# A graph layer on one core: the first unit's products ahead of the second group's transposes, and the first group normalised in two halves

## The chip, the cores and the metric

The kernel runs on one core of a Trainium2 chip. The metric is the device time of one execution in microseconds, lower is better. The numbers of the trace come from one profiled execution; its times count from the start of its span.

## The reference

```
h   = relu(layernorm(x))                 # x: 8192 x 128, normalised over the 128 columns
out = x + 0.9 * (adj @ h) + 0.1 * h0     # adj: 8192 x 8192, h0: 8192 x 128, all float32
```

The product with `adj` is nearly all of the work: 256 MiB of `adj` pass through the core once, while `x`, `h0` and the output are 4 MiB each.

## The kernel before

The host gives `adj` transposed and in blocks. A block is 512 rows of the output (there are 16), and it is summed over 16 units; a unit is four tiles of 128 nodes, so one unit of one block is a load of 1 MiB (`adj_sb`, a ring of 8 places). `x` comes in 8 groups of 8 tiles; a group holds the nodes of two units, so units 0 and 1 need the normalised tiles of group 0, units 2 and 3 those of group 1, and so on. All 64 tiles of the normalised `x` stay in the core's memory for all blocks.

**A float32 product without and with a split.** TensorE takes a tile of `h` as the stationary operand and a 128x512 tile of `adj` as the moving one. The trace shows a plain float32 product as two MATMUL records, called passes below. From unit 10 of the first block on (`FIRST = 10`), three tiles of an even unit and two of an odd one are instead split into leading and trailing parts: ScalarE writes `a1_sb` (line 342), VectorE writes `a2_sb` and `d_sb` (lines 454 and 455), and TensorE then has three shorter products for such a tile (lines 214, 218 and 228). The rest are plain products (line 237). In the first block units 0 to 9 are wholly plain (line 258), since VectorE and ScalarE are then busy with the normalisation.

**How a group is normalised.** TensorE turns the eight tiles of a group of `x` (`turn`, line 198) and writes them to `rows` in PSUM, which holds two groups. A semaphore `rows_ready` is raised after each four tiles. VectorE takes eight `bn_stats` (line 381), then a chain of eleven small operations, with ScalarE's square root (line 289) in the middle, from `gap` (line 385) to `shift` (line 409). ScalarE then writes the eight tiles of `h` with one Relu each (line 300) and raises `h_ready` by one for each. A later copy on ScalarE (line 305) and two operations on VectorE (`trailing_h`, lines 417 and 418) split the tiles of `h` which need it; VectorE does those of group g-1 after its normalisation of group g. After the last `trailing_h`, for group 7, VectorE starts on unit 10 with line 454.

**What sets the order.** Each engine runs its instructions in the order in which its block of the program writes them, and engines meet only at semaphores. TensorE's order in the first block is turn 0, turn 1, unit 0, turn 2, unit 1, turn 3, unit 2 and so on to turn 7, unit 6, and then units 7 to 9. `turn(g)` from g = 2 on waits until group g-2 has been normalised, as it writes over its rows. From group 4 on ScalarE's `normalise(g)` also waits for units to be used (line 319), since `early_h` is a ring of four groups: for group 7 that wait is for eight units, thus for the end of unit 7. The loads are issued by SyncE in the order x 0 (two halves), adj 0, x 1, adj 1, x 2, x 3, adj 2, x 4, adj 3 and on; a unit from the ninth on is loaded once the one in its place is used.

Of the kernel before, what the change touches and what calls it, by code (L numbers as in the profile page):

```python
# [29 lines left out]
EPS = 1e-05  # L30
# [14 lines left out]
def gnn_layer(nc, adj_t, x_t, h_t, out_t):  # L45
# [18 lines left out]
    with ExitStack() as ctx:  # L64
# [124 lines left out]
        def _(pe):  # L189
# [60 lines left out]
            turn(1)  # L250
            for u in range(UNITS):
                if 2 <= u + 1 < GROUPS:
                    turn(u + 1)
                if u < FIRST:
# [5 lines left out]
                    mm.then_inc(unit_used, 1)  # L260
                else:
# [23 lines left out]
        def _(act):  # L285

            def deviation(g):
                act.wait_ge(var_ready, g + 1)
                nc.scalar.activation(std[:, :], var[:, :], ACT.Sqrt).then_inc(std_ready, 1)

            def normalise(g):
                act.wait_ge(scale_ready, g + 1)
                for k in range(TILES_G):
# [14 lines left out]

            deviation(0)
            normalise(0)  # L310
            with act.Fori(1, EARLY) as g:
                deviation(g)
                leading_h(g - 1)
                normalise(g)
            with act.Fori(EARLY, GROUPS) as g:
                deviation(g)
# [3 lines left out]
                normalise(g)  # L320
# [51 lines left out]
        def _(dve):  # L372
            dve.sem_inc(a1_free, SLOTS)

            def normalisation(g):

                STEPS = 6
                for k in range(TILES_G):
# [5 lines left out]
                dve.wait_ge(ln_step, g * STEPS + 1)  # L384
                nc.vector.tensor_tensor(gap[:, :], stats[:, :, 1], stats[:, :, 4], ALU.subtract)
                nc.vector.tensor_tensor(spread[:, :], stats[:, :, 2], stats[:, :, 5], ALU.add)
                nc.vector.tensor_tensor(mean2[:, :], stats[:, :, 1], stats[:, :, 4],
                                        ALU.add).then_inc(ln_step, 1)
                dve.wait_ge(ln_step, g * STEPS + 2)
                nc.vector.tensor_scalar(within[:, :], spread[:, :], 1.0 / F, EPS, ALU.mult, ALU.add)  # L390
                nc.vector.scalar_tensor_tensor(gap2[:, :], gap[:, :], 0.25, gap[:, :],
                                               ALU.mult, ALU.mult).then_inc(ln_step, 1)
                dve.wait_ge(ln_step, g * STEPS + 3)
                nc.vector.tensor_tensor(var[:, :], within[:, :], gap2[:, :], ALU.add).then_inc(var_ready, 1)
                dve.wait_ge(std_ready, g + 1)
                nc.vector.reciprocal(rough[:, :], std[:, :]).then_inc(ln_step, 1)

                dve.wait_ge(ln_step, g * STEPS + 4)
# [23 lines left out]
            with dve.Fori(1, GROUPS) as g:  # L422
                normalisation(g)
                trailing_h(g - 1)
# [77 lines left out]
```

## Time and profile before

| | |
|---|---|
| time, median of 3 runs (lowest to highest) | 812.54 us (812.37 to 812.6) |
| span of the profiled execution | 810.3 us |
| TensorE matmul busy | 792.4 us (98%) |
| VectorE busy | 763.9 us (94%) |
| ScalarE busy | 359.0 us (44%) |
| granted TensorE clock, by the page | full speed in every slice |
| DMA | 347 GB/s over the span |
| chain that ended last | TensorE 72%, VectorE 16%, issue 7%, ScalarE 3%, DMA 1% |

The span runs from the first to the last instruction of the profiled execution and is the time that the profile gives of it; it stands 2.2 us below the median of the timed runs, which also hold what lies around the first and the last instruction. A busy share is an average over the span: here the first 59 us are one stage (loading, normalising and the plain units of the first block), and the rest is another, in which one unit follows another in the same pattern. What a change in the first stage is worth has to be read from the waits in that stage.

### The profile page before, as it was taken

To read this page: it belongs to the slowest core of one execution; us is meant where nothing else is said; L and a number is where in the kernel's file an instruction comes from. 1 tells how busy PE (TensorE), PEld (TensorE's weight loads), DVE (VectorE), ACT (ScalarE), POOL (GpSimd) and SP (SyncE) were. 2 spreads that over 40 slices of the span, in tenths; PEclk is the share of its full clock that TensorE was granted. 3 is DMA by queue.
4 is the path that set the end of the run, shared out by engine and by line. 5 is a ranking of instruction groups with operands and counts; after the bars stand their busy time and mean duration, and the time that the engine had idled before them with its cause. 6 is when DMAs were issued, how large, how long until landed. Compare 5 with 4: busy or idle time off the path is not lost.

```text
span 810.3 us, 8943 instructions
## 1 busy us (share of the span) xinstructions
PE 792.4 (98%) x2725; PEld 507.9 (63%) x2725; DVE 763.9 (94%) x706; ACT 359.0 (44%) x357; POOL 7.9 (1%) x14
## 2 busy tenths in 40 slices
PE   5999999999999999999999999999999999999998
PEld 3446666666666666666666666666666666666665
DVE  5879999999999999999999999999999999999996
ACT  4764444443444444444444444434344344344442
POOL 0110000000000000000000000000000000000000
PEclk9999999999999999999999999999999999999999
DMA  8999999999999999999999999999999999999980
GB/s 344 420 385 341 365 349 336 379 347 362 355 343 358 355 362 347 361 351 343 374 342 370 347 344 369 348 356 356 354 352 353 363 343 369 347 342 374 347 312 14
DMA packets 42923, 281.18 MB, mean 347 GB/s; under 512 B 4768, under 2 KB 4768, under 8 KB 10272
## 3 DMA queue, kind: packets, MB, share of 16 engines
q1 hardware_dynamic: 40608, 276.84, 91.0%
q10 hardware_dynamic: 2304, 4.20, 1.3%
q8 instruction: 6, 0.10, 0.0%
q14 instruction: 5, 0.04, 0.0%
HBM read 276.82 MB, written 4.19 MB: 347 GB/s over the span
## 4 chain that ended last, share of the span: by engine, by line
PE 72%; DVE 16%; issue 7%; ACT 3%; DMA 1%; DVEq 1%; ACTq 0%; SPq 0%
PE large L237 30%; PE large L228 14%; PE small L214 13%; PE small L218 13%; DVE d_sb L455 7%; DVE a_sb L454 6%; ACT a_sb L342 3%; PE large L258 1%; DVE base_sb L435 1%; DMA x_sb<-x_t 1%; DVE stats L381 1%; PE rows L198 0%; ACT plain_h L300 0%; DVEq L381 0%; ACT early_h L300 0%
## 5 line engine op out<-in xcount | busy, mean ns | idle before, releaser
L342 ACT ACTIVATE a_sb<-adj_sb 128x1536 fp32r<-128x1536 f32 x245 | 311.8, 1273 | 418.9 <-PE large L228 418.9
L454 DVE TENSOR_TENSOR a_sb<-adj_sb,a_sb 128x1536 fp32r<-128x1536 f32 x245 | 364.7, 1489 | 22.7 <-ACT a_sb L342 22.6
L455 DVE SCALAR_TENSOR_TENSOR d_sb<-a_sb,adj_sb 128x1536 fp32r<-128x1536 f32 x245 | 364.6, 1488 | 0.0
L237 PE MATMUL large<-adj_sb,plain_h 128*128 128x512 f32 x738 | 356.5, 592 | 0.0
L214 PE MATMUL small<-a_sb,h_sb 128*128 128x512 f32 x613 | 280.1, 554 | 0.0
L214 PEld LDWEIGHTS small<-a_sb,h_sb 128*128 128x128 f32 x613 | 116.0, 189 | 122.6 <-issue 88.2
L237 PEld LDWEIGHTS large<-adj_sb,plain_h 128*128 128x128 f32 x738 | 139.0, 188 | 79.8 <-issue 59.6
L228 PE MATMUL large<-d_sb,e_sb 128*128 128x512 f32 x613 | 182.5, 395 | 3.6 <-DVE d_sb L455 3.6
L218 PE MATMUL small<-a_sb,h_sb 128*128 128x512 f32 x613 | 181.5, 393 | 0.0
L228 PEld LDWEIGHTS large<-d_sb,e_sb 128*128 128x128 f32 x613 | 113.8, 188 | 35.9 <-DVE d_sb L455 10.5
L218 PEld LDWEIGHTS small<-a_sb,h_sb 128*128 128x128 f32 x613 | 115.0, 188 | 27.3
L258 PE MATMUL large<-adj_sb,early_h 128*128 128x512 f32 x50 | 24.0, 613 | 0.0
L198 PE MATMUL rows<-identity,x_sb 128*128 128x128 f32 x64 | 10.5, 313 | 11.1 <-DMA x_sb<-x_t 8.4
L381 DVE BATCH_NORM_STATS2 stats<-rows 128x6 f32 (+1 forms) x64 | 13.5, 282 | 8.0 <-PE rows L198 8.0
L300 ACT ACTIVATE early_h<-rows,shift,rstd (+1 forms) x40 | 15.8, 461 | 5.8 <-DVE shift L409 4.9
L198 PEld LDWEIGHTS rows<-identity,x_sb 128*128 128x128 f32 x64 | 8.4, 160 | 15.8 <-issue 10.2
L258 PEld LDWEIGHTS large<-adj_sb,early_h 128*128 128x128 f32 x50 | 9.4, 201 | 9.2 <-issue 8.2
L258 PE MATMUL large<-adj_sb,plain_h 128*128 128x512 f32 x30 | 14.5, 592 | 0.0
L435 DVE TENSOR_TENSOR base_sb<-base_sb,small_sb 128x512 f32<-128x512 f32 x16 | 10.9, 684 | 3.1 <-ACT small_sb L326 3.1
L326 ACT ACTIVATE small_sb<-small 128x512 f32<-128x512 f32 x16 | 9.3, 582 | 6.0 <-PE small L218 6.0
L429 DVE SCALAR_TENSOR_TENSOR base_sb<-base_sb,x_sb 128x512 f32<-128x512 f32 x16 | 11.0, 686 | 0.0
L444 DVE TENSOR_TENSOR out_sb<-out_sb,base_sb 128x512 f32<-128x512 f32 x15 | 10.4, 691 | 0.5
(29 smaller groups left out, 73.3 us busy)
## 6 DMA issues: line engine op xcount, KB each, us to landing
adj_sb<-adj_t SPq DMA_DIRECT2D x255, 1024.0 KB, 4.8
base_sb<-h_t SPq DMA_DIRECT2D x16, 256.0 KB, 4.9
out_t<-out_sb ACTq DMA_DIRECT2D x16, 256.0 KB, 3.2
x_sb<-x_t SPq DMA_DIRECT2D x7, 512.0 KB, 13.5
adj_sb<-adj_t SPq DMA_DIRECT2D x2, 512.0 KB, 5.0
x_sb<-x_t SPq DMA_DIRECT2D x2, 256.0 KB, 3.2
```

What stands on the lines that cost most here:

```text
L198: mm = nc.tensor.transpose(rows[:, g % 2 * TILES_G + k, :], x_sb[:, g * TILES_G + k, :], identity[:, :])
L214: nc.tensor.matmul(small[:, odd, :], h1_sb[:, PART0[u] + k, :], a1_sb[:, s, k, :], start=(first and k == 0), stop=False)
L218: mm = nc.tensor.matmul(small[:, odd, :], h2_sb[:, PART0[u] + k, :], a2_sb[:, s, k, :], start=False, stop=(last and k == n - 1))
L228: mm = nc.tensor.matmul(large[:, odd, :], e_sb[:, PART0[u] + k, :], d_sb[:, s, k, :], start=False, stop=(last and k == n - 1))
L237: mm = nc.tensor.matmul(large[:, odd, :], stationary(u, k), adj_sb[:, u % RING, k, :], start=(u == 0 and k == k0), stop=False)
L258: mm = nc.tensor.matmul(large[:, 0, :], stationary(u, k), adj_sb[:, u % RING, k, :], start=(u == 0 and k == 0), stop=False)
L300: nc.scalar.activation(tile, rows[:, bass.ds(g % 2 * TILES_G + k, 1), :], ACT.Relu, scale=rstd[:, k:k + 1], bias=shift[:, k:k + 1]).then_i ...
L342: nc.scalar.activation(a1_sb[:, s, 0:n, :], adj_sb[:, u % RING, 0:n, :], ACT.Copy, scale=BELOW).then_inc(a1_ready, 1)
L381: last = nc.vector.bn_stats(stats[:, k, :], rows[:, bass.ds(g % 2 * TILES_G + k, 1), :])
L435: nc.vector.tensor_tensor(base_sb[:, :], base_sb[:, :], small_sb[:, :], ALU.add).then_inc(partly_summed, 1)
L454: nc.vector.tensor_tensor(a2_sb[:, s, 0:n, :], a, a1, ALU.subtract).then_inc(a2_ready, 1)
L455: nc.vector.scalar_tensor_tensor(d_sb[:, s, 0:n, :], a1, 1.0 + 1.0 / HALF, a, ALU.mult, ALU.subtract).then_inc(d_ready, 1)
```

## The change

TensorE's order and the first group's normalisation are altered; what is computed stays. `turn(1)` no longer stands ahead of unit 0 but behind it, and each later `turn(u + 1)` stands behind the products of unit u instead of ahead of them. The normalisation of group 0 is written as two parts of four tiles each: VectorE does the statistics and the whole chain of small operations for tiles 0 to 3, then the same for tiles 4 to 7; ScalarE likewise does a square root and four Relus, twice. The counts on which the later groups wait are raised by one to allow for the extra part.

```diff
--- before.py
+++ after.py
@@ -247,10 +247,7 @@
 
             pe.wait_ge(identity_ready, 1)
             turn(0)
-            turn(1)
             for u in range(UNITS):
-                if 2 <= u + 1 < GROUPS:
-                    turn(u + 1)
                 if u < FIRST:
                     pe.wait_ge(adj_loaded[u % RING], 16 * (u // RING + 1))
                     for k in range(TILES_U):
@@ -258,6 +255,8 @@
                         mm = nc.tensor.matmul(large[:, 0, :], stationary(u, k), adj_sb[:, u % RING, k, :],
                                               start=(u == 0 and k == 0), stop=False)
                     mm.then_inc(unit_used, 1)
+                    if u + 1 < GROUPS:
+                        turn(u + 1)
                 else:
                     if u % len(SPLIT) == 0:
                         pe.wait_ge(h_split, u // len(SPLIT) + 1)
@@ -284,13 +283,13 @@
         @block.scalar
         def _(act):
 
-            def deviation(g):
-                act.wait_ge(var_ready, g + 1)
-                nc.scalar.activation(std[:, :], var[:, :], ACT.Sqrt).then_inc(std_ready, 1)
-
-            def normalise(g):
-                act.wait_ge(scale_ready, g + 1)
-                for k in range(TILES_G):
+            def deviation(n, k0=0, k1=TILES_G):
+                act.wait_ge(var_ready, n + 1)
+                nc.scalar.activation(std[:, k0:k1], var[:, k0:k1], ACT.Sqrt).then_inc(std_ready, 1)
+
+            def normalise(g, n, tiles=range(TILES_G)):
+                act.wait_ge(scale_ready, n + 1)
+                for k in tiles:
                     j, t = k // TILES_U, k % TILES_U
                     if t < SPLIT[j]:
                         tile = early_h[:, bass.ds(g % EARLY * SPLIT_G + sum(SPLIT[:j]) + t, 1), :]
@@ -306,18 +305,20 @@
                                      early_h[:, bass.ds(g % EARLY * SPLIT_G, SPLIT_G), :], ACT.Copy,
                                      scale=BELOW / HALF).then_inc(h1_ready, 1)
 
-            deviation(0)
-            normalise(0)
+            deviation(0, 0, BT)
+            normalise(0, 0, range(BT))
+            deviation(1, BT, TILES_G)
+            normalise(0, 1, range(BT, TILES_G))
             with act.Fori(1, EARLY) as g:
-                deviation(g)
+                deviation(g + 1)
                 leading_h(g - 1)
-                normalise(g)
+                normalise(g, g + 1)
             with act.Fori(EARLY, GROUPS) as g:
-                deviation(g)
+                deviation(g + 1)
                 leading_h(g - 1)
 
                 act.wait_ge(unit_used, (g - EARLY + 1) * len(SPLIT))
-                normalise(g)
+                normalise(g, g + 1)
             leading_h(GROUPS - 1)
 
             def copy_small(i, odd):
@@ -372,41 +373,43 @@
         def _(dve):
             dve.sem_inc(a1_free, SLOTS)
 
-            def normalisation(g):
+            def normalisation(g, n, k0=0, k1=TILES_G):
 
                 STEPS = 6
-                for k in range(TILES_G):
+                for k in range(k0, k1):
                     if k % BT == 0:
                         dve.wait_ge(rows_ready, g * (TILES_G // BT) + (k // BT + 1))
                     last = nc.vector.bn_stats(stats[:, k, :], rows[:, bass.ds(g % 2 * TILES_G + k, 1), :])
                 last.then_inc(ln_step, 1)
 
-                dve.wait_ge(ln_step, g * STEPS + 1)
-                nc.vector.tensor_tensor(gap[:, :], stats[:, :, 1], stats[:, :, 4], ALU.subtract)
-                nc.vector.tensor_tensor(spread[:, :], stats[:, :, 2], stats[:, :, 5], ALU.add)
+                dve.wait_ge(ln_step, n * STEPS + 1)
+                nc.vector.tensor_tensor(gap[:, k0:k1], stats[:, k0:k1, 1], stats[:, k0:k1, 4], ALU.subtract)
+                nc.vector.tensor_tensor(spread[:, k0:k1], stats[:, k0:k1, 2], stats[:, k0:k1, 5], ALU.add)
...
                 if not isinstance(g, int):
                     dve.wait_ge(h_ready, g * TILES_G)
-                nc.vector.scalar_tensor_tensor(rstd[:, :], error[:, :], 1.5, rough[:, :],
+                nc.vector.scalar_tensor_tensor(rstd[:, k0:k1], error[:, k0:k1], 1.5, rough[:, k0:k1],
                                                ALU.add, ALU.mult).then_inc(rstd_ready, 1)
-                dve.wait_ge(rstd_ready, g + 1)
-                nc.vector.scalar_tensor_tensor(shift[:, :], mean2[:, :], -0.5, rstd[:, :],
+                dve.wait_ge(rstd_ready, n + 1)
+                nc.vector.scalar_tensor_tensor(shift[:, k0:k1], mean2[:, k0:k1], -0.5, rstd[:, k0:k1],
                                                ALU.mult, ALU.mult).then_inc(scale_ready, 1)
 
             def trailing_h(g):
@@ -418,9 +421,10 @@
                 nc.vector.scalar_tensor_tensor(e_sb[:, part, :], h1, -(HALF + 1.0), h,
                                                ALU.mult, ALU.add).then_inc(e_ready, 1)
 
-            normalisation(0)
+            normalisation(0, 0, 0, BT)
+            normalisation(0, 1, BT, TILES_G)
             with dve.Fori(1, GROUPS) as g:
-                normalisation(g)
+                normalisation(g, g + 1)
                 trailing_h(g - 1)
             trailing_h(GROUPS - 1)
 
```

TensorE, the start of its program, before (`rows` are the turned tiles of `x`, `large` the sum in PSUM that the products go to):

```order
L198 MATMUL rows<-identity,x_sb 128x128 [waits x_loaded0]
L198 MATMUL rows<-identity,x_sb 128x128 x3
L198 MATMUL rows<-identity,x_sb 128x128 [waits x_loaded1]
L198 MATMUL rows<-identity,x_sb 128x128 x7
L258 MATMUL large<-adj_sb,early_h 128x512 [waits h_ready,adj_loaded0]
L258 MATMUL large<-adj_sb,early_h 128x512 [waits h_ready] x2
L258 MATMUL large<-adj_sb,plain_h 128x512 [waits h_ready]
L198 MATMUL rows<-identity,x_sb 128x128 [waits h_ready,x_loaded2]
L198 MATMUL rows<-identity,x_sb 128x128 x7
```

The same place of the changed kernel:

```order
L198 MATMUL rows<-identity,x_sb 128x128 [waits x_loaded0]
L198 MATMUL rows<-identity,x_sb 128x128 x3
L255 MATMUL large<-adj_sb,early_h 128x512 [waits h_ready,adj_loaded0]
L255 MATMUL large<-adj_sb,early_h 128x512 [waits h_ready] x2
L255 MATMUL large<-adj_sb,plain_h 128x512 [waits h_ready]
L198 MATMUL rows<-identity,x_sb 128x128 [waits x_loaded1]
L198 MATMUL rows<-identity,x_sb 128x128 x7
L255 MATMUL large<-adj_sb,early_h 128x512 [waits h_ready,adj_loaded1]
L255 MATMUL large<-adj_sb,early_h 128x512 [waits h_ready]
```

The eight transposes that wait for `x_loaded1` moved from ahead of the four products of unit 0 to behind them. Nothing was added or taken away on TensorE.

VectorE, the start of its program, before (`stats` are the statistics of a tile, eight columns are eight tiles):

```order
L381 BN_STATS stats<-rows 128x6 [waits rows_ready]
L381 BN_STATS stats<-rows 128x6 x3
L381 BN_STATS stats<-rows 128x6 [waits rows_ready]
L381 BN_STATS stats<-rows 128x6 x3
L385 TENSOR_TENSOR gap<-stats 128x8 [waits ln_step]
L386 TENSOR_TENSOR spread<-stats 128x8
```

And in the changed kernel, where the second wait for `rows_ready` comes only behind the whole chain of the first four tiles:

```order
L382 BN_STATS stats<-rows 128x6 [waits rows_ready]
L382 BN_STATS stats<-rows 128x6 x3
L386 TENSOR_TENSOR gap<-stats 128x4 [waits ln_step]
L387 TENSOR_TENSOR spread<-stats 128x4
L388 TENSOR_TENSOR mean<-stats 128x4
L391 TENSOR_SCALAR within<-spread 128x4 [waits ln_step]
L392 SCALAR_TENSOR_TENSOR gap<-gap 128x4
L395 TENSOR_TENSOR var<-within,gap 128x4 [waits ln_step]
```

The four `bn_stats` of tiles 4 to 7 moved behind `shift` of tiles 0 to 3, and a second chain of eleven small operations follows them; from group 1 on VectorE's instructions are those of before.

## Rows read from the trace of the kernel before

**Rows 1.** Waits, 70 to 810 us: engine and line, releaser, total us, times, longest.

```profile
ACT a_sb L342 <- PE large L228: 409.8, 239, 2.1
...
PE large L228 <- DVE d_sb L455: 3.2, 15, 0.2
```

**Rows 2.** Waits, 0 to 70 us.

```profile
PE rows L198 <- DMA x_sb<-x_t: 8.4, 3, 4.6
DVE stats L381 <- PE rows L198: 8.0, 3, 4.7
...
PE rows L198 <- ACT plain_h L300: 2.7, 3, 1.2
```

**Rows 3.** Chain of waits, 0 to 60 us: start, us, what.

```profile
2.12 8.46 DMA x_sb<-x_t
...
10.62 1.97 PE rows L198 x8
12.59 4.33 PE large L258 x8
16.92 0.45 PE rows L198 x4
...
41.51 1.06 PE rows L198 x8
...
56.68 2.20 DVE d_sb L455
```

**Rows 4.** Timeline, DMA issues, 0 to 12 us: start, us, issue.

```profile
1.66 0.42 SPq L140 DMA_DIRECT2D adj_sb<-adj_t  x1
...
5.09 0.77 SPq L140 DMA_DIRECT2D adj_sb<-adj_t  x1
```

**Rows 5.** DMA issues of 1.5 to 2 us: count, size, us to landing.

```profile
adj_sb<-adj_t SPq DMA_DIRECT2D x1, 1024.0 KB, 7.7
```

**Rows 6.** DMA issues of 5 to 5.8 us.

```profile
adj_sb<-adj_t SPq DMA_DIRECT2D x1, 1024.0 KB, 13.0
```

**Rows 7.** Timeline, VectorE: start, us, operation, [idle before].

```profile
4.74 0.89 DVE L381 BATCH_NORM_STATS2 stats<-rows 128x6 f32<-128x128 f32 x4 [4.74 <-PE rows L198]
...
6.95 0.17 DVE L385 TENSOR_TENSOR gap<-stats 128x8 f32<-128x8 f32 x1
...
8.87 0.17 DVE L409 SCALAR_TENSOR_TENSOR shift<-mean,rstd 128x8 f32<-128x8 f32 x1
11.95 1.69 DVE L381 BATCH_NORM_STATS2 stats<-rows 128x6 f32 x8 [2.92 <-PE rows L198]
...
17.57 1.68 DVE L381 BATCH_NORM_STATS2 stats<-rows 128x6 f32 x8
...
43.48 0.17 DVE L409 SCALAR_TENSOR_TENSOR shift<-mean,rstd 128x8 f32<-128x8 f32 x1
...
45.28 1.67 DVE L381 BATCH_NORM_STATS2 stats<-rows 128x6 f32 x8
...
49.01 0.17 DVE L409 SCALAR_TENSOR_TENSOR shift<-mean,rstd 128x8 f32<-128x8 f32 x1
```

**Rows 8.** Timeline, ScalarE.

```profile
9.07 1.16 ACT L300 ACTIVATE early_h<-rows,shift,rstd 128x128 f32<-128x128 f32 x3 [1.07 <-DVE shift L409]
...
44.00 1.16 ACT L300 ACTIVATE early_h<-rows,shift,rstd  x3 [0.63 <-DVE shift L409]
...
49.75 0.46 ACT L300 ACTIVATE early_h<-rows,shift,rstd  x1 [0.84 <-PE large L258]
```

**Rows 9.** Timeline, weight loads of TensorE, 10 to 17 us.

```profile
13.24 0.34 PEld L258 LDWEIGHTS large<-adj_sb,early_h 128*128 128x128 f32 x1 [0.52 <-issue]
14.09 0.28 PEld L258 LDWEIGHTS large<-adj_sb,early_h 128*128 128x128 f32 x1 [0.52 <-issue]
14.61 0.19 PEld L258 LDWEIGHTS large<-adj_sb,early_h 128*128 128x128 f32 x1 [0.24 <-issue]
15.04 0.19 PEld L258 LDWEIGHTS large<-adj_sb,early_h 128*128 128x128 f32 x1 [0.24 <-issue]
```

More of the change, by code:

```diff
@@ L388, in normalisation @@
+                nc.vector.tensor_tensor(spread[:, k0:k1], stats[:, k0:k1, 2], stats[:, k0:k1, 5], ALU.add)
+                nc.vector.tensor_tensor(mean2[:, k0:k1], stats[:, k0:k1, 1], stats[:, k0:k1, 4],
                                         ALU.add).then_inc(ln_step, 1)
-                dve.wait_ge(ln_step, g * STEPS + 2)
-                nc.vector.tensor_scalar(within[:, :], spread[:, :], 1.0 / F, EPS, ALU.mult, ALU.add)
-                nc.vector.scalar_tensor_tensor(gap2[:, :], gap[:, :], 0.25, gap[:, :],
+                dve.wait_ge(ln_step, n * STEPS + 2)
@@ L392, in normalisation @@
+                nc.vector.tensor_scalar(within[:, k0:k1], spread[:, k0:k1], 1.0 / F, EPS, ALU.mult, ALU.add)
+                nc.vector.scalar_tensor_tensor(gap2[:, k0:k1], gap[:, k0:k1], 0.25, gap[:, k0:k1],
                                                ALU.mult, ALU.mult).then_inc(ln_step, 1)
-                dve.wait_ge(ln_step, g * STEPS + 3)
-                nc.vector.tensor_tensor(var[:, :], within[:, :], gap2[:, :], ALU.add).then_inc(var_ready, 1)
-                dve.wait_ge(std_ready, g + 1)
@@ L396, in normalisation @@
-                nc.vector.reciprocal(rough[:, :], std[:, :]).then_inc(ln_step, 1)
-                dve.wait_ge(ln_step, g * STEPS + 4)
-                nc.vector.tensor_tensor(square[:, :], rough[:, :], rough[:, :], ALU.mult).then_inc(ln_step, 1)
-                dve.wait_ge(ln_step, g * STEPS + 5)
-                nc.vector.scalar_tensor_tensor(error[:, :], square[:, :], -0.5, var[:, :],
+                dve.wait_ge(ln_step, n * STEPS + 3)
+                nc.vector.tensor_tensor(var[:, k0:k1], within[:, k0:k1], gap2[:, k0:k1],
+                                        ALU.add).then_inc(var_ready, 1)
@@ new lines, in normalisation @@
+                dve.wait_ge(std_ready, n + 1)
+                nc.vector.reciprocal(rough[:, k0:k1], std[:, k0:k1]).then_inc(ln_step, 1)
+                dve.wait_ge(ln_step, n * STEPS + 4)
+                nc.vector.tensor_tensor(square[:, k0:k1], rough[:, k0:k1], rough[:, k0:k1],
+                                        ALU.mult).then_inc(ln_step, 1)
+                dve.wait_ge(ln_step, n * STEPS + 5)
+                nc.vector.scalar_tensor_tensor(error[:, k0:k1], square[:, k0:k1], -0.5, var[:, k0:k1],
@@ L402, in normalisation @@
                                                ALU.mult, ALU.mult).then_inc(ln_step, 1)
-                dve.wait_ge(ln_step, g * STEPS + 6)
+                dve.wait_ge(ln_step, n * STEPS + 6)
                 if not isinstance(g, int):
                     dve.wait_ge(h_ready, g * TILES_G)
-                nc.vector.scalar_tensor_tensor(rstd[:, :], error[:, :], 1.5, rough[:, :],
+                nc.vector.scalar_tensor_tensor(rstd[:, k0:k1], error[:, k0:k1], 1.5, rough[:, k0:k1],
                                                ALU.add, ALU.mult).then_inc(rstd_ready, 1)
-                dve.wait_ge(rstd_ready, g + 1)
```

1 line of the change is left out of this document (removed).

## The prediction

> **What bounds the kernel now.** I read the waits by stage first, as the page's shares mix two stages. After 70 us TensorE is the bound: ScalarE waits for it 239 times, 409.8 us in all, and TensorE waits for VectorE only 15 times, 3.2 us in all [rows 1]. The change touches none of that stage, so it can only move the moment at which the stage begins. That moment is in the chain of waits: VectorE's first `d_sb` ends at 56.68 + 2.20 = 58.88 us, and from there TensorE runs [rows 3]. So the question is what sets VectorE's 58.88.
>
> Before it, the chain starts with a transfer of `x` that ends at 2.12 + 8.46 = 10.6 us, goes over the turning of group 1 on TensorE from 10.62 and unit 0's products to 16.92, and then turns to VectorE [rows 3]. VectorE starts the statistics of group 1 at 11.95, of group 2 at 17.57 and of group 7 at 45.28 [rows 7]. The last five periods are (45.28 - 17.57) / 5 = 5.54 us each, and the first is 5.62. VectorE waits for turned rows three times, 8.0 us in all: 4.74 at the start, 2.92 ahead of group 1, and the rest inside group 0 [rows 2, 7]. After 11.95 it never waits for TensorE in a way that the table of waits lists. TensorE instead waits: three times for ScalarE's Relus, 2.7 us in all [rows 2]. Each group is a fixed pass through VectorE with ScalarE's answers in it, so the whole first stage hangs on one number: when the statistics of group 1 begin. What the page shows as a nearly full TensorE is no help there: early in the stage TensorE has work to spare, not time that sets the end.
>
> **The change, step by step.** Unit 0 now comes first, so I need its start. It wants the first Relus and `adj` unit 0. VectorE's first four statistics run 4.74 to 5.63; from the chain's first operation to the first Relu it takes 9.07 - 6.95 = 2.12 us [rows 7, 8]. Halved, the chain can start at about 5.67, so the first Relu starts at 7.8 and its tile is there some 0.46 us later, at 8.3 (0.46 is the length of the single Relu at 49.75 [rows 8]). `adj` unit 0 was issued at 1.66 and landed 7.7 us later, at 9.36 [rows 4, 5]. The transfer is later, so unit 0 starts at 9.4. Without the halves its first tile would come at 9.07 + 0.46 = 9.53: the halves buy under 0.2 us here.
>
> How long unit 0 takes hangs on TensorE's speed. It is four products, eight passes. In the profile the passes at 13.24 and after run at two rates: the weight loads, one at the start of each pass, stand 0.85 us apart (13.24 to 14.09), then 0.52, then 0.43 [rows 9]. So TensorE was at half rate (its 1.2 GHz level, though the page's clock row reads full speed) until part of the way through the pass at 14.09. With c at half rate, c/0.85 + (0.52 - c)/0.43 = 1 gives c = 0.18, a rise at 14.27, 3.65 us after TensorE took up work at 10.62. In the changed kernel it takes up work at 9.4, after an idle time that began at about 6 in both. If the rise comes 3.65 us later, 4.3 passes run at half rate and 3.7 at 0.43, 5.25 us together, and unit 0 ends at 14.65. In general its length is 3.44 us plus half the lag between start and rise.
>
> Then the eight transposes of group 1. `x` group 1 has long landed (10.6). From the end of unit 0's passes in the profile (14.61 + 5 x 0.43 = 16.76, five passes being left after the load at 14.61 by the spacing of 0.43) to the start of the statistics at 17.57 is 0.81 us [rows 7, 9]. So the statistics of group 1 start at 14.65 + 0.81 = 15.46 instead of 11.95: **3.51 us later**. VectorE is free by then: its second half of group 0 starts about 7.7, takes 0.89 for four statistics and 2.12 to the first Relu, about 10.8, and the four Relus end by 12.3. That is the price of eleven small operations and a square root more, and it lies wholly inside the new wait.
>
> What follows moves with VectorE. Two small stalls go. Group 2's statistics came 5.62 instead of 5.54 after group 1's, as TensorE turned group 2 only at 16.92 + 0.45 = 17.37 [rows 3, 7]; now it does so about 1 us ahead of need (unit 1 from 15.7 for 3.44 us, turned by 19.8, needed at 21.0): 0.08 gained. And ScalarE's Relus of group 7 waited for unit 7: `shift` to Relu was 44.00 - 43.48 = 0.52 in group 6 and 49.75 - 49.01 = 0.74 in group 7 [rows 7, 8], so 0.22 is given back. Unit 7 is no later relative to them: turning group 7 waits for Relus that came before 41.51 [rows 3], now about 45.0; with 1.06 for the transposes and 3.44 for unit 7 that makes 49.5, where the Relus of group 7 are due at 49.01 + 0.52 + 3.4 = 52.9. The other turns have over 1 us of slack by the same reckoning. Unit 2, due at about 20.3, needs its `adj`, which landed at 5.09 + 13.0 = 18.1 [rows 4, 6], and the loads are issued in the same order, so no transfer becomes late.
>
> Sum: 3.51 - 0.08 - 0.22 = **3.2 us later** for the first `d_sb`, 58.88 becomes 62.1, and the rest of the program runs from there as before. Against the profiled execution's own span of 810.3 that is 813.5; the timed runs' median of 812.54 stands 2.24 above it, so I forecast 812.54 + 3.2 = **815.8 us**.
>
> **Bounds of the unknown cost.** The trace doesn't show TensorE starting such a unit after a gap, so the lag is bounded from both sides. At no lag at all unit 0 takes 3.44 us, the statistics start at 13.65, and the loss is 1.7 - 0.3 = 1.4 us (813.9). At half rate throughout it takes 6.8 us and the turning is slow too; group 1 took 11.95 - 10.62 = 1.33 from its first transpose to the statistics [rows 3, 7], so 9.4 + 6.8 + 1.33 = 17.53, a loss of 5.3 us (817.8). I take the lag of the row. A landing of `adj` unit 0 that is 0.3 us off moves all of this by as much.
>
> **A rule weighed.** The trace shows the rise 3.65 us after the first transpose of group 1 but only 1.9 us after the first product of unit 0, which began 0.85 us ahead of the load at 13.24 [rows 3, 9]. It doesn't tell which of them TensorE's speed answered to. The Trainium skill (TensorE: Matmul & The Clock Gate, Part 4: PE-mode transpose) says that transposes do not count as activity for the clock in the way that products do. By that rule the lag is the 1.9 us, by the row's plain reading 3.65.
>
> **The rivals.**
> (a) The speed answers to products alone. Unit 0 then takes 3.44 + 0.94 = 4.4 us, the statistics start at 14.6, and the loss is 2.65 - 0.3 = 2.35 us: 814.9. For it: the idle of about 4.6 us before 10.62 and the transposes at half rate. Against: nothing in the trace excludes it.
> (b) The rise comes later or not within unit 0 (a rise at the same clock time as before, 14.27, would be a lag of 4.9 and 816.4; up to the bound 817.8). Also in this case: in unit 10 TensorE now waits some 3 us more in pieces for VectorE, and could fall to half rate again, which at a lag of 3.65 costs 1.8 us.
> (c) Not slower, since TensorE is the bound of the first stage too. Then unit 0's work done early counts: the old order had turning and unit 0 done at 16.92, the new one at about 14.65 + 1.06 = 15.7, a gain of 1.2 us (811.3). It decides if VectorE has nothing queued when the rows of a group come. Against it: in the old order TensorE waits for Relus in three groups and VectorE's period is constant at 5.54 [rows 2, 7].
> (d) The order doesn't do what it says, because unit 0 is held by its transfer: if it landed only after 10.6, unit 0 and the turning would both be late by the difference, 1 us more for 1 us. The row says 9.36, and nothing ahead of it in the queue changes.
>
> **How the numbers follow.** Forecast (a lag near the row's, 815.3 to 816.7): 0.50. (a), 814.4 to 815.2: 0.17. (b) and (d), 816.7 to 818 or more: 0.16. A lag near zero, about 814: 0.09. (c), 811 to 812.5: 0.08, of which 0.03 gains more than 0.2%. 0.2% is 1.6 us, about what a measurement of this kernel can tell from no change; so slower is everything above 814.2: the first three with 0.83 and a third of the lag near zero, 0.86; same 0.11, faster 0.03. The range for 8 in 10 is 813.8 to 817.8, from the bound of no lag to the bound of half rate throughout.
>
> **What would show it.** Right: statistics of group 1 at 15 to 16 us with an idle of 4 to 5 us before them that TensorE's `rows` ended; the periods after at 5.54; first `d_sb` ending near 62; no stage after that of another length. Unit 0's weight loads would show the lag: spacing 0.85 until about 13.1. Wrong: statistics of group 1 before 13.5; a `d_sb` below 60; or a new wait of TensorE on `adj` in units 1 to 5.

## The result and the profile after

The changed kernel takes 815.99 us in the median of five executions (815.56 to 818.02), the kernel before 812.54 (812.19 to 812.82). The medians are 3.4 us apart. The ratio of the two kernels is 1.0053 with a 95% interval of 1.0041 to 1.0065, which is 3.3 to 5.3 us: slower, by 0.5%. The profiled execution of the changed kernel has a span of 813.8 us against 810.3, 3.5 us more, and took 815.56.

The place is the one named. The chain of waits of the changed kernel, from 0 to 70 us (start, us, what):

```profile
1.65 7.56 DMA adj_sb<-adj_t
9.26 5.77 PE large L255 x8
15.03 0.45 PE rows L198 x4
...
58.46 1.67 DVE a_sb L458
60.13 2.20 DVE d_sb L459
```

It begins with `adj` unit 0 now (it lands at 9.2) instead of `x` group 1, then unit 0's eight passes take 5.77 us in the chain, and only behind them, at 15.03, come the transposes of group 1, which stood at 10.62 in [rows 3]. The first `d_sb` ends at 62.33 instead of 58.88, 3.45 us later.

VectorE's timeline (the columns of [rows 7], which these lines answer to):

```profile
7.50 0.88 DVE L382 BATCH_NORM_STATS2 stats<-rows 128x6 f32<-128x128 f32 x4
...
15.69 1.68 DVE L382 BATCH_NORM_STATS2 stats<-rows 128x6 f32 x8 [5.25 <-PE rows L198]
...
21.25 1.67 DVE L382 BATCH_NORM_STATS2 stats<-rows 128x6 f32 x8
...
48.94 1.67 DVE L382 BATCH_NORM_STATS2 stats<-rows 128x6 f32 x8
...
60.05 2.27 DVE L459 SCALAR_TENSOR_TENSOR d_sb<-a_sb,adj_sb 128x1536 fp32r<-128x1536 f32 x1
```

The second half of group 0 starts at 7.50 and is long done when VectorE stands idle for 5.25 us, which TensorE's `rows` end. The statistics of group 1 start at 15.69, 3.74 us later than in [rows 7]. From 21.25 to 48.94 are five periods of 5.54 us, as before.

The weight loads of unit 0 on TensorE, which answer to [rows 9]:

```profile
10.28 0.34 PEld L255 LDWEIGHTS large<-adj_sb,early_h 128*128 128x128 f32 x1 [0.52 <-issue]
11.13 0.34 PEld L255 LDWEIGHTS large<-adj_sb,early_h 128*128 128x128 f32 x1 [0.52 <-issue]
11.98 0.34 PEld L255 LDWEIGHTS large<-adj_sb,early_h 128*128 128x128 f32 x1 [0.52 <-ACT plain_h L299]
12.84 0.34 PEld L255 LDWEIGHTS large<-adj_sb,early_h 128*128 128x128 f32 x1 [0.52 <-issue]
13.59 0.19 PEld L255 LDWEIGHTS large<-adj_sb,plain_h 128*128 128x128 f32 x1 [0.41 <-issue]
14.02 0.19 PEld L255 LDWEIGHTS large<-adj_sb,plain_h 128*128 128x128 f32 x1 [0.24 <-issue]
```

The transposes of group 1 behind unit 0, in TensorE's timeline:

```profile
14.87 1.04 PE L198 MATMUL rows<-identity,x_sb 128*128 128x128 f32 x8
```

Spacings of 0.85, 0.85, 0.86, 0.75, 0.43. The first pass started at 9.43 (10.28 less 0.85), and by the same sum as in the prediction the rise to full rate comes 0.65 us into the stretch at 12.84, at 13.5. From 9.43 to 14.87 the eight passes take 5.44 us.

The waits from 0 to 70 us, which answer to [rows 2]:

```profile
DVE stats L382 <- PE rows L198: 9.9, 2, 5.3
...
PE large L255 <- DMA adj_sb<-adj_t: 3.8, 1, 3.8
...
PE rows L198 <- ACT plain_h L299: 3.2, 3, 1.2
...
PE large L228 <- DVE d_sb L459: 1.2, 1, 1.2
...
PE small L218 <- DVE a_sb L458: 0.9, 1, 0.9
PE small L214 <- ACT a_sb L343: 0.9, 1, 0.9
```

VectorE's wait for rows has grown from 8.0 to 9.9 us in total, with the longest one 5.3. TensorE has three new waits of 0.9, 0.9 and 1.2 us in unit 10: it arrives there early, with nothing to do until VectorE has finished group 7. After 70 us nothing is new (these answer to [rows 1]):

```profile
ACT a_sb L343 <- PE large L228: 413.3, 241, 2.4
...
PE large L228 <- DVE d_sb L459: 3.2, 15, 0.2
```

### The profile page after: what moved, and what is told of

Its sections match the earlier page's. It is cut to its first block, busy times and chain, and to the rows that moved or that the text cites. A ratio compares the mean times of both kernels' runs of the same rounds, so it can differ in the third digit from the quotient of the medians.

```text
span 813.8 us, 8955 instructions
## 1 busy us (share of the span) xinstructions
PE 793.4 (97%) x2725; PEld 507.4 (62%) x2725; DVE 765.3 (94%) x717; ACT 359.3 (44%) x358; POOL 8.0 (1%) x14
## 4 chain that ended last, share of the span: by engine, by line
PE 71%; DVE 17%; issue 7%; ACT 3%; DVEq 1%; DMA 1%; ACTq 0%; SPq 0%
PE large L237 30%; PE large L228 14%; PE small L214 13%; PE small L218 13%; DVE d_sb L459 7%; DVE a_sb L458 6%; ACT a_sb L343 3%; DVE stats L382 1%; DVE base_sb L439 1%; DMA adj_sb<-adj_t 1%; PE large L255 1%; DVEq L382 0%; DVE e_sb L421 0%; ACT std L288 0%; DVE rough L398 0%
## 5 line engine op out<-in xcount | busy, mean ns | idle before, releaser
L382 DVE BATCH_NORM_STATS2 stats<-rows 128x6 f32 (+1 forms) x64 | 13.5, 281 | 9.9 <-PE rows L198 9.9
L255 PE MATMUL large<-adj_sb,plain_h 128*128 128x512 f32 x30 | 14.5, 592 | 0.0
```

Of the source, the lines that this page charges most:

```text
L255: mm = nc.tensor.matmul(large[:, 0, :], stationary(u, k), adj_sb[:, u % RING, k, :], start=(u == 0 and k == 0), stop=False)
L382: last = nc.vector.bn_stats(stats[:, k, :], rows[:, bass.ds(g % 2 * TILES_G + k, 1), :])
```

## A theory and two rivals for the experiments

Theory: the end moves one for one with the start of group 1's statistics, which the new order puts behind unit 0, and unit 0 is long because TensorE comes to it from idle and works at half rate at first. First rival: the extra chain of small operations of the halved normalisation costs the time. Second rival: TensorE itself is the bound, and what is seen on VectorE is only a symptom. A further question came with the spread: the executions of the changed kernel lie over 2.5 us, those of before over 0.6 in the same comparison, and two of the five had a mean granted clock of 0.995 and 0.998.

## Experiment 1: the order alone

The kernel before with only TensorE's order changed.

```diff
             turn(0)
-            turn(1)
             for u in range(UNITS):
-                if 2 <= u + 1 < GROUPS:
-                    turn(u + 1)
...
                     mm.then_inc(unit_used, 1)
+                    if u + 1 < GROUPS:
+                        turn(u + 1)
```

> TensorE's order of the changed kernel with the first group still normalised in one piece. Theory (the loss is the late turning of group 1): unit 0's first tile of h comes at about 9.5 us instead of 7.8, but its adj lands at 9.3, so unit 0 starts at 9.5 instead of 9.3 and the statistics of group 1 at about 15.8; the time is that of the changed kernel within 0.3 us, about 816 us, 3.4 above before. Rival 1 (the extra chain of small operations on VectorE costs the time): about 812.6, as before. Rival 2 (the halves win back a part of what the order costs): 817 or more.

Measured: 817.39 us (815.82 to 818.66, six executions), ratio to before 1.0056 [1.0044, 1.0068]. The order alone brings the whole loss, so the first rival falls. The median is more than I expected by 1.4 us and stands where I had put the second rival of this experiment, that the halves win something back. Two things other than the halves are in it: the two executions with a granted clock of 1.000 took 815.82 and 815.88, while the others had 0.995 to 0.999 and belong at least in part to the second loss below; and the ratio is that of the changed kernel (1.0053) within the intervals. Whether the halves win back a few tenths is not shown. VectorE's timeline in its profile:

```profile
17.12 1.68 DVE L380 BATCH_NORM_STATS2 stats<-rows 128x6 f32 x8 [8.01 <-PE rows L198]
...
61.50 2.27 DVE L454 SCALAR_TENSOR_TENSOR d_sb<-a_sb,adj_sb 128x1536 fp32r<-128x1536 f32 x1
```

And the weight loads of unit 0 on TensorE:

```profile
14.15 0.33 PEld L255 LDWEIGHTS large<-adj_sb,plain_h 128*128 128x128 f32 x1 [0.52 <-issue]
15.00 0.33 PEld L255 LDWEIGHTS large<-adj_sb,plain_h 128*128 128x128 f32 x1 [0.52 <-issue]
```

Here the loads are 0.85 us apart up to the last pass of the unit but one: in this execution nearly all of unit 0 ran at half rate, and the statistics of group 1 start at 17.12. The first `d_sb` ends at 63.77, 4.9 us later than before. That is near the upper bound of the prediction, 17.53.

## Experiment 2: the halves alone

The changed kernel with TensorE's order of before (`turn(1)` ahead of unit 0, each later one ahead of its unit).

> The first group normalised in two halves, with TensorE's order of before. Theory: the second half's Relus end at about 12 us as before, ahead of unit 0, which starts behind the turning of group 1 at 12.4; no start moves, 812.5 us within 0.3. Rival 1 (the halves carry the cost): 815 to 816 us.

Measured: 812.38 us (811.2 to 812.71), ratio 1.0002 [0.9993, 1.0011]. Eleven more operations on VectorE and one more on ScalarE cost nothing that can be measured, as VectorE waits for group 1 anyway. The first rival falls here too. In the profiled execution (811.43 us) the statistics of group 1 start at 11.19, 0.76 earlier than before. That is not the halves: `x` of group 1 landed 7.7 us after its issue at 2.12 there, and 8.5 us after it before. So a single profile can stand 0.8 us off by a transfer alone.

## Experiments 3 and 4: TensorE kept at work ahead of unit 0

The changed kernel with work that nobody reads between the turning of group 0 and unit 0.

```diff
             turn(0)
+            for _ in range(2):                                   # experiment 3
+                nc.tensor.matmul(rows[:, TILES_G:TILES_G + BT, :], x_sb[:, 0, :], x_sb[:, 0:BT, :],
+                                 start=True, stop=True)
+            for k in range(14):                                  # experiment 4, instead of it
+                nc.tensor.transpose(rows[:, TILES_G + k % TILES_G, :], x_sb[:, k % TILES_G, :], identity[:, :])
```

> The changed kernel with two idle products (float32, 128x512, four passes, results overwritten unread) between the turning of group 0 and unit 0, so that TensorE works from 5.5 to about 9 us. Theory (unit 0's first passes run at half rate because TensorE comes from idle): the rise comes before or early in unit 0, whose eight passes take 3.4 to 4 us instead of 5.4; the statistics of group 1 start at 13.6 to 14.2 instead of 15.7 and the time is 1.5 to 2.1 us below the changed kernel, 814 to 814.5, with a smaller spread. Rival (half rate there does not depend on the work before): 816, or more if the idle products end after 9.3.

> As the last, but with fourteen transposes of 128x128 in place of the two idle products, about 3.4 us at half rate. Theory A (transposes raise the clock as products do): as with products, 814 to 814.5 us, unit 0 in 3.4 to 4 us. Theory B (transposes do not count): unit 0 still takes about 5.4 us, statistics of group 1 at 15.7, time 816 us.

Measured with products: 814.1 us (812.87 to 815.71, twelve executions), ratio 1.0026 [1.0018, 1.0035]. The time is as expected, the smaller spread did not come. In the profile of that kernel the loads of unit 0 are 0.43 us apart from the start:

```profile
8.91 0.30 PEld L257 LDWEIGHTS large<-adj_sb,early_h 128*128 128x128 f32 x2 [1.15 <-DMA adj_sb<-adj_t]
9.45 0.19 PEld L257 LDWEIGHTS large<-adj_sb,early_h 128*128 128x128 f32 x1 [0.24 <-ACT plain_h L301]
9.88 0.19 PEld L257 LDWEIGHTS large<-adj_sb,early_h 128*128 128x128 f32 x1 [0.24 <-issue]
```

VectorE's timeline of the same kernel:

```profile
13.27 1.68 DVE L384 BATCH_NORM_STATS2 stats<-rows 128x6 f32 x8 [2.78 <-PE rows L198]
```

The statistics of group 1 start at 13.27, the first `d_sb` ends at 59.93. So idle work on TensorE makes the kernel faster than the changed one, by the two ratios 1.0053 and 1.0026 some 2.2 us: about that much of the loss is the half rate of unit 0, and the rest is unit 0 itself standing ahead.

With transposes: 815.12 us (813.42 to 817.99), ratio 1.0029 [1.002, 1.0038]. That lies between the two theories and settles neither. But both kernels fall into groups by the granted clock. With products the six executions at 1.000 took 812.87 to 813.63 and the six at 0.998 and below took 814.58 to 815.71; with transposes four at 1.000 took 813.42 to 813.99 and seven at 0.998 and below took 814.92 to 817.99. The profile of the transposes was one of the second kind, and it shows where. Two stretches of it (PE busy, weight loads, VectorE, ScalarE, GpSimd, then the granted clock, DMA share and GB/s):

```profile
60.00:65.00 5.00, 4.00 (x8) 2.26 (x9) 4.81 (x4) 1.48 (x1) 0.48 (x1) 0.55 0.21 77
65.00:70.00 5.00, 5.00 (x14) 2.82 (x13) 3.29 (x3) 1.06 (x1) 0.00 (x0) 0.76 0.59 210
```

TensorE's timeline there:

```profile
59.95 1.19 PE L218 MATMUL small<-a_sb,h_sb 128*128 128x512 f32 x3 [0.92 <-DVE a_sb L460]
62.14 1.65 PE L228 MATMUL large<-d_sb,e_sb 128*128 128x512 f32 x3 [1.00 <-DVE d_sb L461]
63.58 3.62 PE L237 MATMUL large<-adj_sb,plain_h 128*128 128x512 f32 x4
```

The three passes at 59.95, between the second and the third wait, take 1.19 us where those of the changed kernel's profile at this place take 0.96, so the fall began there, behind two waits of 0.92. The granted clock is 0.55 and then 0.76, and TensorE's four passes at 63.58 take 3.62 us, where four such passes take 1.88 at full rate (the line at 53.48 in the last profile under experiments 5 and 6). Between the end of the first `d_sb` and the end of the span stand 754.1 us here against 751.4 before and 751.5 after the change. That is a second loss of some 2.7 us, which only some executions have.

## Experiments 5 and 6: the waits in unit 10 filled

The changed kernel again, and beside it the changed kernel with one idle product ahead of each of the three waits in unit 10.

```diff
+            def idle_product():
+                nc.tensor.matmul(rows[:, 0:BT, :], x_sb[:, 0, :], x_sb[:, 0:BT, :], start=True, stop=True)
...
+                if fill:                      # i == 0 and u == FIRST
+                    pe.wait_ge(h_ready, KT)
+                    idle_product()
                 pe.wait_ge(a1_ready, count)
...
+                if fill:
+                    idle_product()
                 pe.wait_ge(a2_ready, count)
...
+                if fill:
+                    idle_product()            # ahead of the wait for d_ready
```

> The changed kernel once more, on the same chip and beside the same runs of before as the next three. Theory: 3.4 us above before in the executions in which TensorE stays at full rate from 16 us on, and some 2 us more in those in which it falls to half rate in or behind its waits of 0.9, 0.9 and 1.2 us in unit 10 of the first block; so a spread of 2 us or more where before has about 1.

> The changed kernel with one idle product (two... four passes' worth at most, about 0.9 us, result unread) ahead of each of TensorE's three waits in unit 10 of the first block. Theory 1 (the upper executions are the half rate behind those waits): they disappear, all executions lie within 1 us or so (only unit 0's lag is left to vary), 3.2 to 4 above before. Theory 2 (the spread comes from unit 0's lag alone): spread as in the changed kernel. If the idle products delay the real ones, all executions are later by up to 0.5 us.

Measured: the changed kernel 816.29 us (815.03 to 817.76), ratio 1.0059 [1.0045, 1.0072]; its five executions were 815.03, 816.09 and 816.29 at a clock of 1.000, and 817.71 and 817.76 at 0.996 and 0.998. The filled kernel 816.51 (816.33 to 816.68), ratio 1.0056 [1.0043, 1.0070]: the upper group is gone, and the spread falls from 2.7 to 0.35 us. The median does not fall; it is 4.6 above before, where 3.2 to 4 was expected. In the profiled execution the reason is a long unit 0, whose eight passes took 6.2 us, so the statistics of group 1 began 4.5 us later than before; the idle products are not the reason there, as the stretches behind that start are as long as in the changed kernel to 0.2 us (the table below). For the other four executions it is not shown. VectorE's timeline of the filled kernel:

```profile
16.47 1.68 DVE L393 BATCH_NORM_STATS2 stats<-rows 128x6 f32 x8 [5.97 <-PE rows L198]
```

TensorE's timeline of it, at unit 10:

```profile
58.03 1.02 PE L210 MATMUL rows<-x_sb 128*128 128x512 f32 x2
...
59.92 1.02 PE L210 MATMUL rows<-x_sb 128*128 128x512 f32 x2
...
61.79 1.02 PE L210 MATMUL rows<-x_sb 128*128 128x512 f32 x2
63.18 0.98 PE L239 MATMUL large<-d_sb,e_sb 128*128 128x512 f32 x3 [0.37 <-DVE d_sb L470]
```

The idle products (line 210) fill the gaps but for 0.37 us, as much as the wait before the change. TensorE's timeline in the repetition of the changed kernel, at full rate before unit 10 and in it:

```profile
53.48 1.88 PE L255 MATMUL large<-adj_sb,early_h 128*128 128x512 f32 x4
...
62.92 0.96 PE L228 MATMUL large<-d_sb,e_sb 128*128 128x512 f32 x3 [1.22 <-DVE d_sb L459]
```

Over all experiments: of the 43 executions of kernels with the late turning and the open waits in unit 10 (the changed kernel 10, experiment 1 six, 3 twelve, 4 eleven, 7 four), 24 had a clock of 0.998 or below; of the 26 with the waits filled (experiments 6, 9 and 10) none had, nor had any of the 65 of the kernel before that ran beside the experiments. The mean clock is a sign and not a proof: one of six executions of experiment 11, which has no such waits, had 0.996 at 810.21 us, inside the range of the others.

## Experiment 7: a longer delay

The changed kernel with two idle products between unit 0 and `turn(1)`.

> The changed kernel with two more idle products (four passes, 1.7 us at full rate, up to 2.5 if the rise comes later) between unit 0 and the turning of group 1. Theory (the end moves one for one with the start of group 1's statistics): statistics at about 17.4 us, periods 5.54 behind them, time 1.7 us above the changed kernel, 5.2 above before. Rival (TensorE's delays are absorbed by slack elsewhere): less than 0.5 us above the changed kernel.

Measured: 819.29 us (818.47 to 820.62, four executions), ratio 1.0097 [1.0081, 1.0112], 3.0 above the changed kernel beside it where 1.7 was expected. All four executions had a clock of 0.996 to 0.998, and the profiled one lost 1.6 us behind the waits of unit 10; so the time holds two things at once and does not measure the delay. The idle products in the profile:

```profile
14.32 1.88 PE L260 MATMUL rows<-x_sb 128*128 128x512 f32 x4
```

They fill 14.32 to 16.03. Unit 0 was short in this execution (its eight passes took 4.8 us, against 5.9 in the repetition), so the statistics of group 1 start at 16.85, only 0.63 later than in the repetition, and not at the 17.4 that I expected:

```profile
16.85 1.68 DVE L386 BATCH_NORM_STATS2 stats<-rows 128x6 f32 x8 [6.38 <-PE rows L198]
...
61.23 2.27 DVE L463 SCALAR_TENSOR_TENSOR d_sb<-a_sb,adj_sb 128x1536 fp32r<-128x1536 f32 x1
```

The first `d_sb` ends at 63.50, 46.65 us behind that start, as in the changed kernel to 0.02 us. No slack takes a part of it up, so the rival falls, by this distance and not by the time.

## Experiments 8 and 11: group 1 earlier

If the start of group 1's statistics sets the end, it must do so in the other direction. The kernel before with `x` of groups 1 and 2 loaded ahead of `adj` unit 0, and the turning order fitted to it:

```diff
-            x_ahead = {0: [1], 1: [2, 3], 2: [4], 3: [5], 4: [6], 5: [7]}
+            x_ahead = {1: [3], 2: [4], 3: [5], 4: [6], 5: [7]}
...
+            load_x(1)
+            load_x(2)
             for u in range(UNITS):
...
-            turn(1)
+            ahead = {0: [1, 2], 1: [3], 3: [4], 4: [5], 5: [6], 6: [7]}     # experiment 8
+            ahead = {0: [1, 2], 1: [3], 2: [4], 4: [5], 5: [6], 6: [7]}     # experiment 11
             for u in range(UNITS):
-                if 2 <= u + 1 < GROUPS:
-                    turn(u + 1)
+                for g in ahead.get(u, []):
+                    turn(g)
```

> The kernel before with x of groups 1 and 2 loaded ahead of adj unit 0, and TensorE turning groups 1 and 2 ahead of unit 0, group 3 ahead of unit 1 and groups 4 to 7 ahead of units 3 to 6. Theory (the start of group 1's statistics sets the end, earlier as well as later): x 1 lands at about 8.1 instead of 10.6, statistics of group 1 start at 9.4 instead of 11.95, later ones 5.54 apart, first d_sb ends at 56.4 and the time is 2 to 2.5 us below before, 810. Rival (TensorE's work becomes the bound when unit 0 starts at 12 or 13 us): 812 or more, with ScalarE's Relus of group 7 waiting for unit 7.

Measured: 810.53 us (809.69 to 811.34), ratio 0.9982 [0.9973, 0.9991], 1.4 us below the runs of before beside it (811.95) where 2 to 2.5 were expected. The direction is as the theory says, the size fell short. VectorE's timeline:

```profile
8.94 1.68 DVE L383 BATCH_NORM_STATS2 stats<-rows 128x6 f32 x8 [0.22 <-PE rows L200]
...
20.08 1.67 DVE L383 BATCH_NORM_STATS2 stats<-rows 128x6 f32 x8
...
26.28 1.68 DVE L383 BATCH_NORM_STATS2 stats<-rows 128x6 f32 x8 [0.58 <-PE rows L200]
```

Group 1's statistics start at 8.94, 3.0 us earlier, and one period is broken: group 4 comes 6.20 us after group 3, with a wait of 0.58 for rows that TensorE turned late. That costs 0.66 us of what the earlier start gives. The first `d_sb` still ends at 56.49, as expected (56.4), since group 1 came earlier than expected (8.94 and not 9.4), and the profiled execution took 809.94, 2.0 below before. Why the median of the eleven executions is only 1.4 below is not shown.

> The version with x of groups 1 and 2 loaded first, but group 4 turned ahead of unit 2 instead of ahead of unit 3. Theory: VectorE's statistics of group 4 came 0.66 us late there (26.28 instead of 20.08 + 5.54), because TensorE turned them late; turned earlier, the period is 5.54 again and the time falls by up to 0.6 us, to about 2 us below before. Rival: TensorE now waits ahead of unit 2 for the Relus of group 2 and unit 7 ends later, so that nothing is gained.

Measured: 809.95 us (809.44 to 810.28), ratio 0.997 [0.9958, 0.9982], so 2.4 us below the kernel before. The wait is gone:

```profile
9.24 1.69 DVE L383 BATCH_NORM_STATS2 stats<-rows 128x6 f32 x8 [0.37 <-PE rows L200]
...
20.35 1.67 DVE L383 BATCH_NORM_STATS2 stats<-rows 128x6 f32 x8
...
25.89 1.67 DVE L383 BATCH_NORM_STATS2 stats<-rows 128x6 f32 x8
```

The periods are 5.54 us but for the first (5.57), and the first `d_sb` ends at 56.28. Of the 0.66 us a part does not come back, for the reason that the rival named: unit 7 ends later, and ScalarE's Relus of group 7 wait for it. Its timeline:

```profile
47.16 1.16 ACT L302 ACTIVATE early_h<-rows,shift,rstd  x3 [1.03 <-PE large L260]
```

The wait was 0.84 in [rows 8] and is 1.03 here, so 0.2 us go there. This is the fastest version found; it beats both kernels. The gain of the second step alone (810.53 to 809.95) comes from two comparisons, so it is seen in the trace rather than in the times.

## Experiments 9 and 10: unit 0 alone

Both additions together: idle work ahead of unit 0 as in experiments 3 and 4, and the filled waits of experiment 6.

> The changed kernel with both additions: two idle products between the turning of group 0 and unit 0, and one idle product ahead of each of the three waits in unit 10. Theory (two separate losses to the half rate, unit 0 and unit 10): all executions in the lower group that the idle products alone had, 813 to 813.7 us, spread under 1 us. Rival (the upper group of that kernel comes from unit 0): still two groups, 2 us apart.

> As the last with fourteen transposes in place of the two idle products, so that what varies is unit 0 alone. Theory A (transposes raise the clock as products do): 813 to 813.7 us, as with products. Theory B (transposes do not count): 815.3 to 816.5 us, as the changed kernel with the idle products in unit 10. Mixed executions over 813 to 816 would say that transposes count less or only at some phases.

Measured with products: 813.49 us (813.03 to 813.96, eleven executions), ratio 1.0015 [1.0006, 1.0023]. One group, as the theory of two separate losses says. Against experiment 6, which has the same filled waits and a cold unit 0 (816.51, ratio 1.0056), the idle products gain about 3 us, near the most that eight passes at full rate can (3.4). With transposes: 813.72 (813.04 to 815.6, ten executions), ratio 1.0022 [1.0013, 1.0031]; seven lie at 813.04 to 813.92, the same as with products, and three at 815.23 to 815.6. In the profile, the idle transposes alone, those up to 6.6 us (durations min, median, max in ns):

```profile
L262 PEld LDWEIGHTS rows<-identity,x_sb x7: 230/230/230, 5.2 to 6.5; 128*128 128x128 f32 x7
L262 PE MATMUL rows<-identity,x_sb x6: 421/421/421, 5.4 to 6.5; 128*128 128x128 f32 x6
```

And from 7 us on:

```profile
L262 PE MATMUL rows<-identity,x_sb x8: 272/282/421, 6.7 to 7.8; 128*128 128x128 f32 x8
L262 PEld LDWEIGHTS rows<-identity,x_sb x6: 141/150/230, 6.9 to 7.7; 128*128 128x128 f32 x6
```

The weight loads fall from 230 to 141 ns and the transposes from 421 to 272 ns: TensorE went to full rate while it had run nothing but transposes. So transposes can raise the clock by themselves. In three executions out of ten they seem not to have done so in time; none of the three was profiled. The profile of experiment 4 is such a case: its fourteen transposes took 421 ns each to the last, and the rise came only in unit 0. Why it differs from one execution to the next is open; the moment of the rise also moved between profiles in which unit 0 comes from idle, by the spacing of the loads: 12.2 us (experiment 7), 13.5 and 14.5 (the changed kernel, twice), 15.0 (experiment 6) and 15.9 (experiment 1).

## One line through all profiles

Each row is one profiled execution, in us: the start of group 1's statistics, the end of the first `d_sb`, the span, and the two differences.

| kernel | statistics 1 | `d_sb` end | span | `d_sb` - statistics | span - `d_sb` |
|---|---|---|---|---|---|
| before | 11.95 | 58.87 | 810.3 | 46.92 | 751.4 |
| changed | 15.69 | 62.32 | 813.8 | 46.63 | 751.5 |
| 1 order alone | 17.12 | 63.77 | 816.9 | 46.65 | 753.1 |
| 2 halves alone | 11.19 | 58.17 | 809.6 | 46.98 | 751.4 |
| 3 idle products | 13.27 | 59.93 | 811.5 | 46.66 | 751.6 |
| 4 idle transposes | 15.44 | 62.08 | 816.2 | 46.64 | 754.1 |
| 5 changed, again | 16.22 | 62.87 | 814.5 | 46.65 | 751.6 |
| 6 waits filled | 16.47 | 63.12 | 814.8 | 46.65 | 751.7 |
| 7 delay | 16.85 | 63.50 | 816.7 | 46.65 | 753.2 |
| 8 x first | 8.94 | 56.49 | 808.1 | 47.55 | 751.6 |
| 9 products and fill | 14.09 | 60.73 | 812.2 | 46.64 | 751.5 |
| 10 transposes and fill | 13.87 | 60.50 | 811.9 | 46.63 | 751.4 |
| 11 x first, turn 4 earlier | 9.24 | 56.28 | 807.8 | 47.04 | 751.5 |

With TensorE's new order the middle part is 46.63 to 46.66 us in every profile, 0.29 less than the 46.92 of before. The last part is 751.4 to 751.7 but for three executions, those of experiments 1, 4 and 7, which fell to half rate in unit 10 and lost 1.6 to 2.7 us there. But for experiments 8 and 11, which have other orders, the start of one group of instructions and that fall account for every span of the new order to 0.2 us.

## Where the prediction was right and where not, step by step

- **The bound.** Right: VectorE's pass through the groups, not TensorE, sets the end of the first stage. Experiments 7, 8 and 11 move the end with the start of group 1's statistics in both directions, and experiment 1 shows that the order alone does it.
- **Unit 0's start, forecast 9.4.** It began at 9.26 by the matmul records and waited for its transfer, as said. Whether the halves gain the 0.2 us that I gave them, the runs don't resolve. TensorE's idle time ahead of it began at 5.46, not at about 6 as before; no term of the sum uses that.
- **Unit 0's length, forecast 5.25 us from a lag of 3.65.** 5.44 us in the profile, with a lag of about 4.1 from the first pass. In other profiles the same eight passes, also coming from idle, took 4.8 us (experiment 7), 5.9 (the repetition), 6.2 (experiment 6) and 6.4 (experiment 1). By the prediction's own formula those are lags of 2.7, 4.9, 5.4 and 6.0 us. I had carried the lag of one row over as if it were fixed; it is not, and that it came within 0.4 us in the first profile is in part luck. This is the largest uncertain term of the sum, and the bounds that I gave, no lag to half rate throughout, hold all of these.
- **The statistics of group 1, forecast 15.46.** 15.69.
- **The two small gains, forecast 0.08 and 0.22 us.** 0.06 (group 2's statistics come 5.56 behind group 1's) and 0.21 (from the statistics of group 7 to `d_sb` it is 11.11 us instead of 11.32). They are the 0.29 by which the middle part of the table is shorter, to 0.02.
- **The extra chain at no cost.** Right, experiment 2.
- **Sum, forecast 3.2 us and 815.8.** 3.45 in the trace at the first `d_sb` and 3.4 in the medians. The closeness is better than the working deserved, as the lag could have been 2 us longer, and as two of the five first executions hold a loss that the sum left out.
- **Rival (a), that only products raise the clock.** It would have given 814.9; experiment 10 shows a rise within transposes alone, so it falls. The Trainium skill (TensorE: Matmul & The Clock Gate, Part 4: PE-mode transpose), from which it came, says that the full clock does not engage for transposes; here their duration fell from 421 to 272 ns in the middle of a run of them, and the measurement decides.
- **The side remark under (b), that TensorE could fall to half rate in unit 10, at 1.8 us.** This I had as a possibility at the upper edge. It came in four of the ten timed executions of the changed kernel and cost 1.6 to 2.7 us in the three traces that show it, which are of other kernels with the same waits. Here the prediction fell short: it had the mechanism, but left it out of the sum and gave it too little weight: 0.16 stood on 816.7 and more, and four of the ten executions came there. The median stays clear of most of it only since fewer than half of the executions have it, and one of the first five lay at 818.02, above the range of 813.8 to 817.8.
- **Rivals (c) and (d).** Both fall. TensorE's early unit 0 brought no gain, and in experiments 8 and 11 the end moved earlier with group 1's statistics although unit 0 came later. And `adj` unit 0 landed at 9.2, ahead of 10.6.

## What to carry to other kernels

Before moving work into an engine's idle time, find whose start the moved work now stands ahead of: here TensorE had stood idle for 4.64 us ahead of `turn(1)`. With unit 0 moved there it still stood idle for 3.80 us, waiting for unit 0's transfer, and the engine that mattered got its input 3.7 us later. A product that ran right after idle time took up to twice as long here (passes of 0.85 us instead of 0.43), and for how long it did so changed from one execution to the next, so such a gap is worth less than its length and a forecast of it needs a range. And an engine that arrives early at a point where it then waits in pieces may pay once more behind the waits. A few idle products there made the time steady, and loading the input of the true bound first was worth more than either part of the change.

## What the runs showed of the hardware

- The page's granted clock reads 1.00 in its first slices before and after the change, while passes there take 0.85 us instead of 0.43 (the 1.2 GHz level instead of 2.4). The row does show the later fall, 0.55 and 0.76 in experiment 4. Durations of single instructions are the safer sign at a kernel's start.
- TensorE fell to half rate behind waits of 0.9, 0.9 and 1.2 us with 1 us of work between them (experiments 1 and 7), in experiment 4 behind the first two of them already. With the waits filled no execution of 26 showed a fall. The Trainium skill (TensorE: Matmul & The Clock Gate, Why this matters for your kernels) advises against long idle gaps between bursts of matmuls; here none was longer than 1.23 us, and short ones were enough.
- Transposes alone raised the clock (421 to 272 ns), though not in every execution: in the profile of experiment 4 fourteen of them stayed at 421 ns.
- Where unit 0 came from idle, TensorE reached full rate 2.7 to 6.0 us after the start of its first pass (five profiles).
